# The state product behind the second layer's block in the last chunk of a tile

### What is the reference?

```python
xn = _layernorm(x)
# attention part
t   = (einsum('btd,dpa->btpa', xn, W_U) * W_V).sum(-1) + einsum('btd,dp->btp', xn, W_toP)
Fg  = sigmoid(einsum('btd,dp->btp', xn, W_F))
lam = sigmoid(einsum('btp,pr->btr', Fg, W_lam))
u_in = einsum('btp,pr->btr', t, B_mat)
s_seq = scan(lambda s, l, u: l * s + u, lam, u_in)        # over the 1024 tokens
t_tilde = t + einsum('btr,rp->btp', s_seq, C_mat)          # the state product
attn = einsum('btp,pd->btd', t_tilde, W_fromP)
# feed-forward part, hidden width 1024
h = bitlinear(xn, w_fc) + gate * (xn @ v.T @ fast_b.T @ u.T)
r = maximum(h, 0)
out = x + attn + bitlinear(r * r, w_proj)
```

### What was edited?

`c_product(i + 1)` stood in chunk 7 between `hidden(i, k, 7)` and `project(i, 5)`. It now stands behind `project(i, 5)`, as the last thing of the tile, ahead of `hidden` of the next tile's chunk 0. Nothing else differs.

```diff
                         if h == 6:
                             t_product(i + 1, k + 1)
-                        if h == 7:
-                            c_product(i + 1)
                     if h == 4 and not first:
                         turn_y(i - 1)
 ...
                         project(i, h - LAG)
                     elif not first:
                         project(i - 1, h - LAG + H)
+                    if h == 7 and not last:
+                        c_product(i + 1)
```

### What did one profiled run look like?

One profiled execution on the slowest core, in us unless ns is written; L12 is line 12 of the kernel. 1 busy time (PEld: TensorE's weight loads), 2 busy tenths in 40 slices (PEclk: granted clock), 3 DMA queues, 4 the chain that ended last, 5 costly groups with the idle time before them and its releaser, 6 DMA issues.

```text
span 835.3 us, 13538 instructions
## 1 busy us (share of the span) xinstructions
PE 809.6 (97%) x3794; PEld 665.7 (80%) x3794; DVE 647.6 (78%) x1196; ACT 506.7 (61%) x843; POOL 222.8 (27%) x753
## 2 busy tenths in 40 slices
PE   2889999999999999999999999999999999999997
PEld 2778888888888888888888888888888888888875
DVE  4768887778887777888777888777788877788764
ACT  3666665566666566666556666656666655666663
POOL 4342213333222333221333322233322133332100
PEclk9999999999999999999999999999999999999999
DMA  8000111110111110111111011111011111101001
GB/s 265 5 0 1 52 51 50 52 34 18 51 51 50 50 50 7 43 50 50 50 50 34 17 50 50 50 50 50 10 40 50 50 50 50 36 15 51 26 25 51
DMA packets 37946, 37.36 MB, mean 45 GB/s; under 512 B 2704, under 2 KB 37280, under 8 KB 37920
## 3 DMA queue, kind: packets, MB, share of 16 engines
q1 hardware_dynamic: 36000, 36.51, 13.5%
q10 hardware_dynamic: 1920, 0.54, 0.3%
HBM read 20.27 MB, written 16.78 MB: 44 GB/s over the span
## 4 chain that ended last, share of the span: by engine, by line
PE 94%; issue 2%; POOL 2%; DVE 1%; ACT 1%; DMA 0%; DVEq 0%; ACTq 0%; POOLq 0%
PE bank L828 27%; PE bank L821 27%; PE bank L761 21%; PE bank L822 7%; PE bank L774 4%; PE bank L842 3%; PE bank L803 1%; PE bank L804 1%; PE bank L794 1%; PE bank L793 1%; PE bank L892 0%; DVE xn L573 0%; POOL newton L361 0%; POOL newton L360 0%; PE bank L857 0%
## 5 line engine op out<-in xcount | busy, mean ns | idle before, releaser
L445 ACT ACTIVATE r_buf<-bank,s 128x512 f32<-128x512 f32 x256 | 176.5, 689 | 284.6 <-PE bank L822 283.0
L616 DVE CAST q_h<-q_buf 128x512 fp32r<-128x512 f32 x256 | 110.3, 431 | 152.0 <-ACT q_buf L451 150.3
L618 DVE TENSOR_TENSOR q_l<-q_buf,q_h 128x512 fp32r<-128x512 f32 x256 | 205.5, 803 | 8.8
L828 PE MATMUL bank<-q_h,tern 128*128 128x512 f32 x512 | 205.2, 401 | 0.8 <-DVE q_l L618 0.8
L821 PE MATMUL bank<-xT_h,tern 128*128 128x512 f32 x512 | 199.6, 390 | 0.3 <-ACT low_st L500 0.3
L828 PE MATMUL bank<-q_l,tern 128*128 128x512 f32 x512 | 199.8, 390 | 0.0
L821 PE MATMUL bank<-xT_l,tern 128*128 128x512 f32 x512 | 199.4, 389 | 0.0
L374 POOL TENSOR_TENSOR fg_l<-fg,fg_h 128x512 fp32r<-128x512 f32 x32 | 48.6, 1520 | 489.5 <-ACT fg_h L425 489.5
L451 ACT ACTIVATE q_buf<-r_buf 128x512 f32<-128x512 f32 x256 | 161.6, 631 | 10.9
L821 PEld LDWEIGHTS bank<-xT_h,tern 128*128 128x128 f32 x512 | 96.1, 188 | 21.3 <-ACT low_st L500 0.8
L821 PEld LDWEIGHTS bank<-xT_l,tern 128*128 128x128 f32 x512 | 96.1, 188 | 20.3
(11 more groups left out here) (138 smaller groups left out, 1144.1 us busy)
## 6 DMA issues: line engine op xcount, KB each, us to landing
xbuf<-L_attn_x SPq DMA_DIRECT2D x32, 512.0 KB, 4.3
out<-obuf SPq DMA_DIRECT2D x31, 512.0 KB, 3.0
wfc_nat<-L_ffn_w_fc SPq DMA_DIRECT2D x1, 1024.0 KB, 12.4
wpj_nat<-L_ffn_w_proj SPq DMA_DIRECT2D x1, 1024.0 KB, 9.5
wu_nat<-L_attn_W_U SPq DMA_DIRECT2D x1, 512.0 KB, 9.1
out<-obuf SPq DMA_DIRECT2D x2, 256.0 KB, 2.1
wv_all<-L_attn_W_V ACTq DMA_DIRECT2D x1, 256.0 KB, 5.6
wtop_nat<-L_attn_W_toP ACTq DMA_DIRECT2D x1, 128.0 KB, 6.9
```

The costliest lines, as they stand in the source:

```text
L445: act.activation(r_buf[:, h % 2, :], p_bank[h % 2][:, :], ACT.Relu, scale=s1[:, h:h + 1]).then_inc(r_done, 1)
L616: dve.tensor_copy(q_h[:, h % QR, :], q_buf[:, h % QR, :]).then_inc(qh_done, 1)
L618: dve.tensor_tensor(q_l[:, h % QR, :], q_buf[:, h % QR, :], q_h[:, h % QR, :], ALU.subtract).then_inc(ql_done, 1)
L828: ins = pe.matmul(y_bank[g][:, :], tern2[:, h, g * P:(g + 1) * P], m[:, h % QR, :], start=False, stop=(h == H - 1 and m is q_l))
```

### How long did it take before?

| | before |
|---|---|
| median of 3 runs | 838.09 us (837.06 to 838.54) |
| profiled execution, span | 835.3 us |
| TensorE matmul (PE) | 809.6 us, 97% |
| TensorE weight load (PEld) | 665.7 us, 80% |
| VectorE (DVE) | 647.6 us, 78% |
| ScalarE (ACT) | 506.7 us, 61% |
| GpSimd (POOL) | 222.8 us, 27% |
| granted TensorE clock | 9 tenths or more of full speed in every slice |

### What happened to the run time?

The kernel needs nearly the same time, 0.37% less.

| | before | after |
|---|---|---|
| median | 838.09 us (837.06 to 838.54) | 833.42 us (831.39 to 835.40), 7 runs |
| profiled execution, span | 835.3 us | 831.5 us |
| TensorE matmul (PE) | 809.6 us | 806.7 us |
| weight loads before L803 that waited for `s_st` | 10.1 us, 31 times | none |
| weight loads before L774 that waited for `xn` | 4.1 us, 2 times | 13.5 us, 32 times |

The ratio of after to before is 0.9963, 95% interval 0.9945 to 0.9980: 3.1 us less, between 1.7 and 4.6. The forecast was 6.1 us less.

What follows compares the result with a forecast made beforehand. The prediction took TensorE to bound the kernel, busy 809.6 of 835.3 us. Its one term, 31 tiles x 0.20 us = 6.2 us less, gave 832.0 us, between 830.6 and 834.2, with chance 0.92 for faster.

Steps and rivals of the forecast that it cites:

- the hole at the state product: TensorE, from chunk 7's last matmul to the block of chunk 5: 0.89 us for three matmuls where 0.68 would do.
- the wait for the state is a hole on its path: Weight loads before L803 idle 10.1 us, 31 times, for VectorE's s_st; 0.21 us lost on the path setting the end.
- The forecast size of the hole: At the state product, 31 tiles x 0.20 us = 6.2 us gained; 8.9 us as a bound.
- the second layer's block of chunk 5 fills the hole without waiting: Before the state product, four matmuls, 0.91 us, go into the hole; their operand q_l is ready at 408.41, start 410.74.
- ScalarE's `t_high` starts as before: First reader of the product, whose end moves from 411.55 to 412.26; it stands behind chunk 7's square, ending 412.30.
- The step that failed: At the state product, the hole counts in full, 0.20 us per tile, since TensorE has no other steady wait.
- The way to a slower kernel: Late t_high or VectorE split makes TensorE wait 0.3 us per tile at second layer's block: 3.1 us slower; chance 0.02.

### Why the gain was half of what was forecast

- **The main cause.** The move closed the hole at the state product, about 0.2 us per tile, but TensorE then came to the transposes of xn that much earlier against VectorE. VectorE writes xn at the end of the same string of work that had made the state late: scan, split of the state, split of chunk 6, norm (which writes xn). The weight load of the transposes (L774) now comes 0.23 us late in one tile and 0.29 in the next, by turns, and TensorE loses 0.07 and 0.13 us there. With VectorE's norm moved ahead of the split of chunk 6 as well, the changed kernel took 830.51 us instead of 833.58 in runs on the same chip: 0.9915 of the kernel before (0.9898 to 0.9932) instead of 0.9964 (0.9942 to 0.9985). The 31 tiles behind the first one's chunk 7 took 753.91 us instead of 757.64. The same edit of the norm without the move gave 837.15 against 837.66 us, a ratio of 0.9992 with 1 inside its interval.
- **The forecast that TensorE bounds the kernel and that the wait for the state is a hole on its path: right.** With the scan and the writes of `s_st` earlier, and TensorE's order untouched, the kernel took 831.25 us, 0.9921 of before.
- **The forecast size of the hole, 31 x 0.20 = 6.2 us: right, with some luck.** The 31 tiles took 760.52 us before and 753.91 with neither wait, 6.61 us less, or 0.21 per tile. The forecast read 0.21 in one tile. In the trace the three matmul distances around the state product lose 0.21 and 0.14 us by turns, and 0.42 in the first tile; some 0.03 us per tile more is lost in the matmuls just behind. That one tile of the larger kind stood for the mean was not known.
- **The forecast that the second layer's block of chunk 5 fills the hole without waiting: right.** Seven matmuls in a row, these four and the state product's two among them, now take 1.59 us.
- **The forecast that ScalarE's `t_high` starts as before: nearly.** The state product ends at 409.87 + 0.39 = 410.26 and ScalarE's square of chunk 7 at 410.29; `t_high` starts at 410.38. Counted from chunk 7's last matmul, it starts 0.19 us later than before (1.87 against 1.68 us). No second layer's block waits for it in the steady tiles, and the changed kernel with the norm earlier, which has the same late product, loses nothing by it: its 31 tiles took 753.91 us, against 753.96 with the product in its old place and the scan earlier.
- **The step that failed** is that the hole could be counted in full, since TensorE has no other steady wait. The term for what the wait for xn gives back stood at nothing. The list of waits before the change does name only two for xn, both in the start, but it leaves out short ones: xn was written at 413.25 and its weight load came at 413.30, 0.07 us later than due, and so in every tile behind the first. This lateness was still free. Coming 0.2 us earlier made it cost. The forecast looked for what the move makes later (the state product, `t_high`) and not at what TensorE now reaches earlier. The missing term measured 3.73 us, 0.12 per tile, and 6.61 - 3.73 = 2.88 us is what the 31 tiles gained. About 3.1 us of the 3.73 is seen in the stretch of the transposes, the rest in small pieces, most of it in the matmuls just behind.
- **The way to a slower kernel** was sought at the second layer's blocks, behind `t_high` and the splits. The profile after shows no steady wait there. A new wait did come, at the first operand behind the moved code that VectorE writes late, which is xn.
- **The measured 3.1 us** (interval 1.7 to 4.6) and the 2.88 us of the 31 tiles agree within the spread. Two profiles of the changed kernel differ by 1.6 us in span and by nothing in these tiles: the difference lies in the preparation and the first tile. The medians' difference, 838.09 - 833.42 = 4.7 us, may hold some of that; this was not shown.

### What carries over to other kernels?

When a wait is removed from the engine that bounds the kernel, everything behind it comes earlier by that time, so list the next operands that another engine writes, with the time between the write and the use. Where one has no time to spare, part of the gain goes there: here 0.12 of 0.21 us per tile. Take the use at the weight load and not at the matmul, since the load is what waits first. The 0.20 us between the write of xn and its matmul looked like room, but the load came 0.05 us behind the write, and that is no room: the loads that the profile shows waiting, for `s_st` before the change (410.77 to 410.82) and for xn after it (411.25 to 411.30), come 0.05 us behind the write too. In the changed kernel with the norm earlier, where the load waited for nothing, the time was 0.8 to 0.9 us in the middle tiles. If one producer's chain feeds both the removed wait and the next, shorten or reorder that chain: moving the scan alone gave 6.6 us, twice what moving its reader gave.

### What did the runs show of the hardware that was not expected?

The weight loads at the state product before the change (L803 is its first matmul; a load is due 0.23 us after the one ahead of it):

```profile
410.29 0.19 PEld L822 LDWEIGHTS bank<-z_st,low_st 128*128 128x128 f32 x1
410.82 0.19 PEld L803 LDWEIGHTS bank<-s_st,cc_h 128*128 128x128 f32 x1 [0.35 <-DVE s_st L610]
```

- A late weight load costs less than its lateness, and in two parts. Before the change, the load of L803 came at 410.82, 0.3 us late, and the matmul 0.08 us late; the next matmul then followed after 0.34 us and not 0.23. Together with the next distance, 0.24, that makes 0.21 us. At the transposes, a load 0.29 us late delayed their start by 0.08 us and stretched them from 0.79 to 0.84 us, 0.13 in all. Beyond a free part the cost grew as fast as the lateness: at the transposes 0.07 us late cost nothing, 0.23 cost 0.07, 0.29 cost 0.13 and 0.52 cost 0.35; ahead of the state product 0.24 cost 0.14, 0.30 cost 0.21 and 0.52 cost 0.42. Normally each load runs under the matmul ahead of it (the load of L822 at 410.78, its matmul at 411.00). The Trainium skill's page "TensorE: Matmul & The Clock Gate", in "Step-by-step: what each phase is for", says that TensorE pulls a weight load ahead of matmuls in flight while the matmuls keep their order; the traces agree, with a lead of 0.22 us, which a load that waits for its operand loses first.
- The tiles repeat very closely: 757.64 us for 31 tiles in both profiles of the changed kernel, 753.91 and 753.96 us in the two kernels that wait for neither operand, while the spans of the changed kernel's two profiles differ by 1.6 us. Comparing this stretch tells effects apart that the runs' spread hides.
- The duration that the profile gives for a matmul did not fall to its cost where nothing waits: 0.39 us a row at a distance of 0.23. The Trainium skill's page "Perfetto Trace Analysis", in "Tensor Engine Instruction (MATMUL, LD_WEIGHTS)", says that a matmul's end is estimated and not observed; the traces here agree as far as 0.39 and 0.23 show, and all sums above go by starts.
